# The mean and gamma of a layer norm in one VectorE operation, inside a gated attention and FFN block

### Which function is being tuned?

```python
def layernorm(x): return (x - mean(x)) / sqrt(var(x) + 1e-5)          # over the last axis

def xattn(n, ctx):                                 # n = layernorm(x)
    q, k, v = n @ Wq + bq, ctx @ Wk + bk, ctx @ Wv + bv    # 16 heads of 64
    out = softmax(q k^T / 8) v                     # 77 keys a head
    out = out @ Wo + bo + n                        # this is "y" in the kernel
    return (out - mean(out)) * rsqrt(var(out) + 1e-5) * ln_gamma + ln_beta

def ffn(u):                                        # u = layernorm(x1)
    h = bit_linear(u, w1)                          # rows to 8 bits, weights to -1, 0, 1
    h = silu(depthwise_conv1d(h, conv_w, conv_b))  # 3 taps along the sequence
    return bit_linear(h, w2)

x1  = x  + tanh(g_xattn) * xattn(layernorm(x), ctx)
out = x1 + tanh(g_ffn) * ffn(layernorm(x1))
```

### What was edited?

GpSimd's operation on a row of y that subtracted the mean and multiplied by the reciprocal deviation, and the one that multiplied by gamma, are gone. VectorE, straight behind the variance, computes (y - mean) * gamma in one scalar_tensor_tensor. GpSimd then multiplies by the reciprocal deviation alone, and adds beta as before. With the power and the residual sum, which stay as they are, GpSimd has four operations a row in place of five.

```diff
             def gated(b, t):
                 ...
                 wait(pool, y_rstd_ready, b, t, NT)
-                pool.tensor_scalar(yt, yt, y_mv[:, t % 2, 0:1], y_rstd[:, t % 2, :], ALU.subtract, ALU.mult)\
-                    .then_inc(yn_ready, 1)
+                wait(pool, y_centred, b, t, NT)
+                pool.tensor_scalar(yt, yt, y_rstd[:, t % 2, :], None, ALU.mult).then_inc(yn_ready, 1)
                 wait(pool, yn_ready, b, t, NT)
-                pool.tensor_tensor(yt, yt, gamma_g, ALU.mult).then_inc(yn_gamma, 1)
-                wait(pool, yn_gamma, b, t, NT)
                 pool.tensor_tensor(yt, yt, beta_g, ALU.add).then_inc(yn_beta, 1)
             ...
             def y_rows(b, t):
                 ...
                 nc.vector.tensor_scalar(y_var[:, t % 2, :], y_mv[:, t % 2, 1:2], EPS, None, ALU.add)\
                     .then_inc(y_var_ready, 1)
+                nc.vector.scalar_tensor_tensor(yt, yt, y_mv[:, t % 2, 0:1], gamma_g, ALU.subtract, ALU.mult)\
+                    .then_inc(y_centred, 1)
```

More of the change, by code:

```diff
@@ L246, in flamingo_gated_block @@
         yn_ready = sem("yn_ready")
-        yn_gamma = sem("yn_times_gamma")
+        y_centred = sem("y_centred_times_gamma")
         yn_beta = sem("yn_plus_beta")
```

### Where does the old version spend its time?

The page is one execution under the profiler, slowest core; times in us unless marked ns, Lnnn a source line. Parts: engine busy times, 40 slices in busy tenths (PEclk is TensorE's granted clock), DMA queues, the critical chain, the costliest instruction groups (busy, mean ns, idle before and its releaser), DMA issues. The chain is left out here.

```text
span 644.4 us, 8962 instructions
## 1 busy us (share of the span) xinstructions
PE 514.8 (80%) x2663; PEld 426.1 (66%) x2663; DVE 462.5 (72%) x964; ACT 424.1 (66%) x1498; POOL 391.0 (61%) x394
## 2 busy tenths in 40 slices
PE   4978997899899988998998889989988975477045
PEld 3666876787687766876877668768866754254033
DVE  1264655545567989985777999868779898459956
ACT  1255766467787867789697776896987656548224
POOL 2042687746569888585588895866798866500021
PEclk9978999799999989998999999989999888699657
DMA  7600000000100010001100000011000000010002
GB/s 259 219 1 1 1 2 33 2 1 1 34 1 2 1 33 2 2 0 34 67 1 2 33 2 0 2 34 67 1 1 2 0 2 0 1 66 0 0 0 67
DMA packets 13097, 15.60 MB, mean 24 GB/s; under 512 B 1442, under 2 KB 12025, under 8 KB 13049
## 3 DMA queue, kind: packets, MB, share of 16 engines
q1 hardware_dynamic: 13049, 15.03, 6.9%
HBM read 10.83 MB, written 4.19 MB: 23 GB/s over the span
## 5 line engine op out<-in xcount | busy, mean ns | idle before, releaser
L696 ACT ACTIVATE E<-pS,smax 128x77 f32<-128x77 f32 x512 | 160.7, 353 | 18.2 <-DVE smax L1024 17.9
L1468 PE MATMUL pO<-vo_sb,pT_sb 128*128 128x256 f32 x640 | 156.8, 386 | 5.2 <-ACT pT_sb L653 5.2
L524 POOL TENSOR_TENSOR E<-E,srec 128x462 f32<-128x462 f32 (+1 forms) x96 | 86.4, 913 | 106.6 <-DVE srec L1029 105.6
L1468 PEld LDWEIGHTS pO<-vo_sb,pT_sb 128*128 128x128 f32 x640 | 118.4, 193 | 23.4 <-ACT pT_sb L653 8.4
L696 ACT ACTIVATION_READ_ACCUMULATOR E<-pS,smax 128x1 f32 x512 | 120.3, 236 | 0.0
L1455 PE MATMUL pS<-qk_hi,xT_hi 128*128 128x462 f32 (+1 forms) x192 | 77.5, 407 | 4.2 <-DVE xT_lo L976 3.7
L653 ACT ACTIVATE pT_sb<-pT 128x512 f32<-128x512 f32 (+1 forms) x96 | 52.3, 546 | 29.5 <-PE pT L1439 29.5
L1024 DVE TENSOR_REDUCE smax<-pS 128x6 f32<-128x462 f32 (+1 forms) x96 | 55.1, 576 | 20.9 <-PE pS L1455 20.8
L1493 PE MATMUL pH<-uT_hi,w1T 128*128 128x512 f32 x112 | 51.0, 455 | 23.4 <-DVE Z L1090 21.1
L1455 PE MATMUL pS<-qk_lo,xT_hi 128*128 128x462 f32 (+1 forms) x192 | 69.0, 363 | 0.0
L516 POOL TENSOR_TENSOR Z<-Z 128x1024 f32<-128x1024 f32 x8 | 26.7, 3359 | 65.5 <-ACT Z L752 65.5
(11 more groups left out here) (176 smaller groups left out, 1170.4 us busy)
## 6 DMA issues: line engine op xcount, KB each, us to landing
x_rows<-in_x SPq DMA_DIRECT2D x8, 512.0 KB, 3.5
out<-X SPq DMA_DIRECT2D x8, 512.0 KB, 2.9
Z<-in_L_xattn_Wk SPq DMA_DIRECT2D x1, 1024.0 KB, 5.7
Z<-in_L_xattn_Wv SPq DMA_DIRECT2D x1, 1024.0 KB, 7.1
Z<-in_L_xattn_Wq SPq DMA_DIRECT2D x1, 1024.0 KB, 9.3
wo_sb<-in_L_xattn_Wo SPq DMA_DIRECT2D x1, 1024.0 KB, 6.7
Z<-in_L_ffn_w SPq DMA_DIRECT2D x1, 1024.0 KB, 7.4
X<-in_L_ffn_w SPq DMA_DIRECT2D x1, 1024.0 KB, 9.7
```

Of the source, the lines that this page charges most:

```text
L524: pool.tensor_tensor(e, e, r, ALU.mult).then_inc(probs_ready, 1)
L696: last = nc.scalar.activation(E[:, t % 2, h * NK:(h + 1) * NK], pS[:, g, at:at + NK], ACT.Exp, bias=smax[:, t % 2, h:h + 1], accum_out=ssu ...
L1468: last = nc.tensor.matmul(pO[:, 0:D], pT_sb[:, k0 + k, :], vo_sb[:, k0 + k, :], start=(k0 + k == 0), stop=(k0 + k == NKT - 1))
```

### How fast was the old version?

| | before |
|---|---|
| time, median of 3 runs (lowest to highest) | 644.42 us (643.49 to 645.3) |
| the profiled execution's own time / its span | 646.19 us / 644.4 us |
| TensorE busy | 514.8 us, 80% |
| VectorE busy | 462.5 us, 72% |
| ScalarE busy | 424.1 us, 66% |
| GpSimd busy | 391.0 us, 61% |

### Did it help?

The kernel now needs 0.99% less time.

| | before | after |
|---|---|---|
| median time (lowest to highest) | 644.64 us (643.49 to 645.3, 4 runs) | 637.75 us (637.17 to 639.93, 4 runs) |
| the profiled execution's own time / its span | 646.19 / 644.4 us | 639.93 / 638.1 us |
| VectorE busy | 462.5 us | 472.1 us |
| GpSimd busy | 391.0 us | 366.6 us |

The ratio is 0.9901, with a 95% interval of 0.9874 to 0.9929: 6.9 us faster by the medians.

A forecast was written before the change was run, and what follows sets the result against it. The prediction took a loop through GpSimd's x1 and VectorE's statistics as the bound: 26.1 us of waits less 14.4 us of added work is 11.7 us, two thirds taken as 8 us, so 644.4 - 8 = 636.4 us, range 629 to 643.

The forecast's parts named there:

- The loop through two engines: GpSimd finishes row t of x1, VectorE's statistics wait for it, with softmax maximum, silu and taps behind; neither engine alone binds.
- The saving on GpSimd, put at 1.5 us a row: Two GpSimd operations of 1.28 and 0.75 us a row become one estimated at 0.5 us, saving 1.5 us.
- All 26.1 us of waits to be emptied: VectorE's idle time before the x1 statistics, 19 waits of 1.4 us each, goes when rows are ready 1.5 us earlier.
- The new VectorE operation at 0.45 us, 14.4 us in all: VectorE gets 32 more operations, sized after the nearest fused one of 128x256 at 0.48 us.
- the left tap's 0.44 us of idle time: In steady slots the new VectorE operation fills the gap where the left tap waits 0.44 us for ScalarE.
- A part of the removed wait comes back: Part of a removed x1 wait returns on VectorE as a wait for scores, mixed values or ScalarE.
- The sum, 8 us, and the time, 636.4 us: 26.1 us of waits less 14.4 us of work is 11.7 us; two thirds, 8 us, taken off 644.4 us.
- the two thirds: Share of the 11.7 us kept as gain, 8 us, for returning waits and added work falling into idle time.
- The way to the slower side: TensorE's scores and value products hold VectorE behind the old wait; half of 14.4 us stretches full slots: 651 us; slower 0.13.

### Why was the prediction right, and where its steps were off?

The main cause is that GpSimd gets sooner through a row of y to x1 and to the silu behind it. In a steady slot x1 is ready 0.83 us sooner after y's variance, VectorE's idle time ahead of the x1 statistics falls from 1.43 to 0.63 us, and the slot from 14.57 to 13.74 us; over the whole kernel that idle time falls from 26.1 to 12.9 us. With one spare GpSimd operation put into the changed kernel so that x1 was late again it took 647.98 us, 1.0035 times the time before; with the same operation a little later in GpSimd's list, behind x1 and the silu, 636.95 us, 0.9866 times. The list of operations is the same in the two. So it is worth nothing that GpSimd works less behind the silu. Ahead of the silu it is not so: with the spare operation directly behind x1 the kernel took 641.15 us, and only 4.4 us of the gain were left.

VectorE feels the earlier x1 in two places. One is the wait ahead of the x1 statistics. The other is its own silu: in all nine slots that end with y's third, fourth or fifth tile (three in each sequence with FFN work) it ended 1.1 us after GpSimd's silu product, before and after the change. In the slot that ends with y's fifth tile the two come apart, and the product decides: that slot got 0.9 to 1.6 us shorter with a wait of 0.44 us to lose, and with the spare operation ahead of x1 it took 16.73 to 17.15 us without any wait for x1, as long as before. In the steady slots both came about 0.8 us sooner, and the runs do not show which of them counts there. The kernel before, with nothing but the x1 statistics moved to a later place in VectorE's order, took 637.39 us, 0.987 times; there VectorE's silu also changed places with GpSimd's in the steady slots, so that this run does not settle it either.

Point by point:

- **The loop through two engines**, with GpSimd's x1 holding up VectorE: right in that GpSimd's way to x1 holds VectorE up, by the 647.98 us with x1 late again and the 636.95 us with the same work behind the silu. That VectorE is held up by the wait ahead of the x1 statistics, and by that alone, was too narrow: the tie of its silu to GpSimd's silu product was left out.
- **The saving on GpSimd, put at 1.5 us a row**: too large by nearly half; x1 came 0.83 us sooner. The operation that multiplies by the reciprocal deviation alone was sized after one with an immediate and a per-row operand, 477 ns, and measured 987 ns in the mean (median 934). The row of x, which GpSimd does just ahead of y's row, went from 1.23 to 1.52 us in the steady slot, because the new VectorE operation runs beside it; with that operation taken out alone it was back at 1330 ns in the mean, from 1553.
- **All 26.1 us of waits to be emptied**: this step failed for that reason. 13.2 us went (26.1 - 12.9), and 0.6 us is left in each steady slot. The mean of 1.4 us a wait also hid that half of the 26.1 us lay in the first sequence, in six waits of 0.40 to 4.24 us; there 6.0 us went, and the sequence got no shorter.
- **The new VectorE operation at 0.45 us, 14.4 us in all**: its median was 0.48 us, but it sums to 19.9 us, as it takes 0.8 to 1.2 us in ten of the rows. What counts is what it costs the kernel: 7.5 us when added alone to the kernel before (653.07 against 645.54 us), 8.1 us when taken out of the changed one (629.63 against 637.75 us; 9.0 us by the gains over the kernel before that was timed with each). It does fall into the left tap's 0.44 us of idle time in the steady slots, as forecast.
- **A part of the removed wait comes back**: right, and the first sequence shows where. There the four waits for x1 at its start fall from 12.1 to 7.2 us, but the sequence takes 109.95 us in place of 108.19: the new operation lengthens y's row, and what is taken from the wait for x1 turns into waits for the exponents and for the product with the values. VectorE's timeline after the change, in that sequence's fourth tile (the wait ahead of that y was 1.12 us before):

```profile
102.44 0.19 DVE L1027 RECIPROCAL srec<-ssum 128x6 f32<-128x6 f32 x1 [1.21 <-ACT E L694]
104.89 0.42 DVE L1034 TENSOR_TENSOR y<-pO,xn 128x256 f32<-128x256 f32 x1 [2.26 <-PE pO L1468]
```

- **The sum, 8 us, and the time, 636.4 us**: 6.9 us and 637.75 us were measured. That they came so close is in part luck. Two sizes were off in opposite directions and the two thirds covered both: GpSimd's part gains 15.9 us by itself (629.63 against 645.54 us) where 26.1 us was put, and VectorE's costs 7.5 to 9.0 us where 14.4 us was put; 11.7 us was to be the net before the deduction.
- **The way to the slower side**, waits just behind the old one and an operation that stretches full slots: it happened in the first sequence (1.8 us) and, in the three others, in the slot that ends with y's seventh tile, each 0.35 us longer, and was outweighed elsewhere.
- **Not foreseen**: VectorE's silu in the slot that ends with y's fifth tile. It starts no earlier and shrinks from 2.65 to about 1.6 us, as GpSimd's product, 1.1 us after which it ends, comes 0.9 us sooner; that pays for the new operation there (0.9 us). Those slots get 0.9 to 1.6 us shorter with a wait of only 0.44 us to lose. The slot behind it in the third sequence goes the other way by luck of the order: 14.72 to 15.59 us, its silu 1.37 us before and 2.71 us after.

### What carries over to other kernels?

Where one engine waits for another's result in the middle of its list, look at the time from its own last input to that result, not at the busy sum of the engine that makes it: here 0.83 us on that way was the whole gain of a steady slot, and the same 0.8 us of work put back behind the result and the silu cost nothing (636.95 us). Then look for a second thing that the same way sets: here an operation of VectorE ended 1.1 us after one of GpSimd's, wherever it had started, and emptying the wait ahead of it alone gained nothing in such a slot (16.58 to 16.60 us in the third sequence). Before moving work across, try to let the waiting engine ask later; with that alone the kernel took 637.39 us here, against 637.75 us with the change. And price an operation on VectorE together with what GpSimd does beside it: here one on two SBUF tensors lengthened a neighbour that the change had not touched.

### What did the hardware show beyond that?

VectorE and GpSimd held each other up when VectorE's operation read two SBUF tensors. VectorE's silu, one fused operation on two SBUF tensors of 128x1024, took 1.22 us when it started 0.02 us ahead of GpSimd's product, which then took 3.43 us; when GpSimd was first they took 2.65 and 2.37 us. GpSimd paid in both orders: when it was first, its next operation, the sum, began 1.0 us before VectorE's silu ended and took 3.22 us, against 2.37 us when VectorE had been first. What the order decided was VectorE's time. In the same way the new operation started 0.06 us ahead of GpSimd's row of x and lengthened it from 1.23 to 1.52 us, and the left tap, which stood beside that row before and reads one of its operands from PSUM, did not (1.28 us on VectorE, 1.23 us on GpSimd). The Trainium skill, "SBUF — State Buffer", section "Who interferes with whom", says that a VectorE instruction with two SBUF inputs contends with a GpSimd instruction that reads SBUF, and that one with at most one SBUF input does not, outside the two-port modes. The trace agrees on both, by the numbers just given.

On GpSimd a tensor_scalar of 128x256 took 0.48 us with an immediate and a per-row operand, 0.93 us with a per-row operand alone and 1.23 us with two. Why the middle one is not as cheap as the first was not tried and stays open.
